# Expert rows in four transfers, an earlier second state-space chunk, and output weights side by side

### What does this kernel compute?

```python
h = A * h + u                                             # state-space scan over the tokens
y = einsum('lbn,dn->bld', hs, C_w) + x * D_param
logits = einsum('GSM,ME->GSE', x, router_w)               # router on the normalized tokens
dispatch, combine = _gating_top2(logits, C)               # top two experts, C = 140 slots per group
expert_inputs = einsum('GSEC,GSM->EGCM', dispatch, x)
layer_w0 = einsum('EGCM,EMH->EGCH', expert_inputs, w0)    # M = 256, H = 1368
layer_w1 = einsum('EGCM,EMH->EGCH', expert_inputs, w1)
hidden = gelu(layer_w0) * layer_w1
...                                                       # hidden @ wo (H -> M), weighted by combine, added to h
```

### What does the change do?

Three things change. The rows of a chunk of an expert come in four transfers in place of two: partitions 0 to 111 and the rest, for the first two tiles together and for the third. In the second chunk of the state-space stage (c = 1) ScalarE makes the high parts of the state and of the next normalized chunk ahead of the state norm, and VectorE makes their low parts and adds the first chunk's output ahead of the state statistics. The high and low parts of the output weights lie side by side in one tensor, so that one product of 512 columns gives high by high in the left half of a bank and high by low in the right half, and low by high adds to the left half. ScalarE then takes the right half times the gate, and VectorE joins it with the left half times the gate.

```diff
@@ -68,2 +68,3 @@
 BIG = 65536.0
+ROW_SPLIT = 112
 ROWS_PAD = 10144
@@ -235,5 +236,4 @@
         mlo = sbuf(ctx, "mlo", [P, NH, NC], F32R)
-        wohi = sbuf(ctx, "wohi", [P, NH, D], F32R)
+        wo2 = sbuf(ctx, "wo2", [P, NH, 2, D], F32R)
         gap0 = sbuf(ctx, "gap0", [P, 1232])
-        wolo = sbuf(ctx, "wolo", [P, NH, D], F32R)
         gap1 = sbuf(ctx, "gap1", [P, 800])
@@ -242,3 +242,5 @@
         ys_first = [sbuf(ctx, f"yf{i}", [SMAX, D]) for i in range(ST)]
-        gap4 = sbuf(ctx, "gap4", [P, 5096 - 1840 - ST * D])
+        gap4 = sbuf(ctx, "gap4", [P, 680])
+        yt = [sbuf(ctx, f"yt{i}", [SMAX, D]) for i in range(ST)]
+        gap5 = sbuf(ctx, "gap5", [P, 5096 - 1840 - 680 - 2 * ST * D])
         whi = sbuf(ctx, "whi", [P, 2 * KD, H], F32R)
@@ -288,3 +290,3 @@
         w_load wo_load w_hi w_lo wo_hi wo_lo row0 row1 row2 gx_ps gx_hi gx_lo meta
-        up_ps gl_done hm_done mhi_done mlo_done y_ps y_sb added0 added1 added2""".split()
+        up_ps gl_done hm_done mhi_done mlo_done y_ps y_low y_sb added0 added1 added2""".split()
         s = {n: sem(n) for n in names}
@@ -387,6 +389,8 @@
             ex = xrows.rearrange("(e r) n -> e r n", e=E)[bass.ds(e, 1)]
-            sp.dma_start(gr[j][0:a, 0:2, :],
-                         ex[:, c0:c0 + 2 * a, :].rearrange("e (t p) n -> (e p) t n", p=a)).then_inc(row_loaded[j], 16)
-            sp.dma_start(gr[j][0:last, 2, :],
-                         ex[:, c0 + 2 * a:c0 + n, :].rearrange("e p n -> (e p) n")).then_inc(row_loaded[j], 16)
+            for p0, p1 in ((0, ROW_SPLIT), (ROW_SPLIT, a)):
+                sp.dma_start(gr[j][p0:p1, 0:2, :],
+                             ex[:, c0:c0 + 2 * a, :].rearrange("e (t p) n -> (e p) t n", p=a)[p0:p1]).then_inc(row_loaded[j], 16)
+            for p0, p1 in ((0, ROW_SPLIT), (ROW_SPLIT, last)):
+                sp.dma_start(gr[j][p0:p1, 2, :],
+                             ex[:, c0 + 2 * a + p0:c0 + 2 * a + p1, :].rearrange("e p n -> (e p) n")).then_inc(row_loaded[j], 16)
 
@@ -864,3 +868,3 @@
 
-                pe.wait_ge(row_loaded[j], e * 32 + 32)
+                pe.wait_ge(row_loaded[j], e * 64 + 64)
                 if not first:
@@ -933,3 +937,3 @@
                         pe.wait_ge(s["y_sb"], q * ST + (ST, ST - 1, ST + 1)[t])
-                        o = O[0:a, (t % 2) * 512:(t % 2) * 512 + D]
+                        o = O[0:a, (t % 2) * 512:(t % 2) * 512 + 2 * D]
                         for i, (h0, hn) in enumerate(HT):
@@ -940,5 +944,4 @@
                             lh, ll = mhi[0:hn, i, a0:a0 + a], mlo[0:hn, i, a0:a0 + a]
-                            nc.tensor.matmul(o, lh, wohi[0:hn, i, :], start=i == 0, stop=False)
-                            nc.tensor.matmul(o, lh, wolo[0:hn, i, :], start=False, stop=False)
-                            ins = nc.tensor.matmul(o, ll, wohi[0:hn, i, :], start=False, stop=i == NH - 1)
+                            nc.tensor.matmul(o, lh, wo2[0:hn, i].rearrange("p c n -> p (c n)"), start=i == 0, stop=False)
+                            ins = nc.tensor.matmul(o[:, 0:D], ll, wo2[0:hn, i, 0, :], start=False, stop=i == NH - 1)
                         ins.then_inc(s["y_ps"], 1)
@@ -1113,5 +1116,9 @@
                 n = c + 2 * NCH
+                if c == 1:
+                    state_hi(c, u)
+                    act.wait_ge(s["so_ps"], c)
+                    ln_hi(act, n + 1, 1 - u)
                 if live(c, -2):
                     state_norm_act(act, n + 2, c + 2)
-                if c:
+                if c > 1:
                     state_hi(c, u)
@@ -1123,3 +1130,3 @@
                     rows_rstd(c - 2)
-                if c and live(c, -1):
+                if c > 1 and live(c, -1):
                     act.wait_ge(s["so_ps"], c)
@@ -1147,3 +1154,3 @@
                 hn = HT[i][1]
-                nc.scalar.activation(wohi[0:hn, i, :], wost[0:hn, i, :], ACT.Copy).then_inc(s["wo_hi"], 1)
+                nc.scalar.activation(wo2[0:hn, i, 0, :], wost[0:hn, i, :], ACT.Copy).then_inc(s["wo_hi"], 1)
 
@@ -1184,10 +1191,5 @@
                         act.wait_ge(s["meta"], q + 1)
-
-                        if first:
-                            if j == 2:
-                                act.wait_ge(added[t], 32)
-                        else:
-                            act.wait_ge(added[t], q * 16)
-                        nc.scalar.activation((ys_first if first and j == 1 else ys)[t][0:a, :], O[0:a, (t % 2) * 512:(t % 2) * 512 + D], ACT.Copy,
-                                             scale=gate[j][0:a, t:t + 1]).then_inc(s["y_sb"], 1)
+                        act.wait_ge(s["y_sb"], q * ST + t + 1)
+                        nc.scalar.activation(yt[t][0:a, :], O[0:a, (t % 2) * 512 + D:(t % 2) * 512 + 2 * D], ACT.Copy,
+                                             scale=gate[j][0:a, t:t + 1]).then_inc(s["y_low"], 1)
 
@@ -1549,4 +1551,9 @@
                     less_max((c - ROUTE + 1) // 2)
+                if c == 1:
+                    state_lo(c, u)
                 if live(c, 2):
                     rows_stats(c - 2)
+                if c == 1:
+                    ln_lo(dve, n + 1, 1 - u)
+                    add_out(c - 1)
                 if c in (1, 3):
@@ -1561,5 +1568,5 @@
                     choose((c - ROUTE + 1) // 2)
-                if c and live(c, -1):
+                if c > 1 and live(c, -1):
                     ln_lo(dve, n + 1, 1 - u)
-                if live(c, 1):
+                if c > 1 and live(c, 1):
                     add_out(c - 1)
@@ -1578,3 +1585,3 @@
 
-                dve.wait_ge(row_loaded[j], e * 32 + 32)
+                dve.wait_ge(row_loaded[j], e * 64 + 64)
 
@@ -1598,3 +1605,3 @@
                 dve.wait_ge(s["wo_hi"], e * NH + i + 1)
-                nc.vector.tensor_tensor(wolo[0:hn, i, :], wost[0:hn, i, :], wohi[0:hn, i, :].bitcast(F32),
+                nc.vector.tensor_tensor(wo2[0:hn, i, 1, :], wost[0:hn, i, :], wo2[0:hn, i, 0, :].bitcast(F32),
                                         ALU.subtract).then_inc(s["wo_lo"], 1)
@@ -1641,2 +1648,16 @@
 
+                    def join(t):
+                        a = slot_tiles(n)[t][1]
+                        dve.wait_ge(s["y_low"], q * ST + t + 1)
+                        if first:
+                            if j == 2:
+                                dve.wait_ge(added[t], 32)
+                        else:
+                            dve.wait_ge(added[t], q * 16)
+                        stand_alone(dve)
+                        nc.vector.scalar_tensor_tensor((ys_first if first and j == 1 else ys)[t][0:a, :],
+                                                       O[0:a, (t % 2) * 512:(t % 2) * 512 + D],
+                                                       gate[j][0:a, t:t + 1], yt[t][0:a, :],
+                                                       ALU.mult, ALU.add).then_inc(s["y_sb"], 1)
+
                     for i, (h0, hn) in enumerate(HT):
@@ -1659,3 +1680,7 @@
                         choose(LAST)
+                        join(0)
                         place(LAST, late_before)
+                    if first:
+                        for t in range(1 if j == 0 else 0, ST):
+                            join(t)
                     if j < NJ - 1:
@@ -1666,2 +1691,5 @@
                         take_meta(e + 1, 0)
+                    if not first:
+                        for t in range(ST):
+                            join(t)
```

### Where does the old version spend its time?

One profiled execution on the slowest core, in us unless ns is written; L12 is line 12 of the kernel. 1 busy time (PEld: TensorE's weight loads), 2 busy tenths in 40 slices (PEclk: granted clock), 3 DMA queues, 4 the chain that ended last, 5 costly groups with the idle time before them and its releaser, 6 DMA issues.

```text
span 1385.8 us, 27587 instructions
## 1 busy us (share of the span) xinstructions
PE 1331.8 (96%) x9634; PEld 1297.1 (94%) x9634; DVE 794.3 (57%) x1965; ACT 687.9 (50%) x1507; POOL 423.9 (31%) x410
## 2 busy tenths in 40 slices
PE   8989998999989899899999999999999999999997
PEld 8978887899989899899999999999999999999997
DVE  5688886788878887344444445445445445435432
ACT  4644544788867656344344344344334344434432
POOL 1476673211102877831111111111111111111111
PEclk9999999999999999899999999999999999999999
DMA  8393003000001232443212213202213202210100
GB/s 270 130 204 71 0 0 122 1 0 0 0 10 54 78 102 55 138 110 93 74 23 89 75 23 92 65 13 82 75 22 92 66 15 83 70 21 7 11 9 9
DMA packets 91190, 84.96 MB, mean 61 GB/s; under 512 B 41676, under 2 KB 82056, under 8 KB 90872
## 3 DMA queue, kind: packets, MB, share of 16 engines
q1 hardware_dynamic: 46296, 70.14, 16.6%
q0 software_dynamic: 44544, 13.22, 6.6%
q10 hardware_dynamic: 288, 0.79, 0.2%
HBM read 56.90 MB, written 32.56 MB: 65 GB/s over the span
## 4 chain that ended last, share of the span: by engine, by line
PE 60%; DMA 1%; issue 1%; POOL 1%; DVE 1%; ACT 0%; POOLq 0%; SPq 0%; DVEq 0%
PE S L579 7%; PE S L580 7%; PE S L581 7%; PE O L941 7%; PE O L943 6%; PE O L942 6%; PE R L579 6%; PE R L581 6%; PE R L580 6%; PE X L871 1%; POOL xrows L1745 1%; DMA gr<-xrows 1%; DMA xrows<-rows,slot 0%; DVE gxlo L1593 0%; ACT gxhi L1144 0%
## 5 line engine op out<-in xcount | busy, mean ns | idle before, releaser
L1769 POOL DMA_INDIRECT out_h<-ys,tix x69 | 146.1, 2118 | 635.6 <-ACT ys L1191 392.5
L1645 DVE TENSOR_TENSOR hm<-gl,S 128x374 f32<-128x374 f32 (+1 forms) x144 | 78.3, 544 | 330.2 <-ACT gl L1201 330.2
L941 PE MATMUL O<-wohi,mhi 128*124 128x256 f32 (+3 forms) x792 | 224.4, 283 | 0.0
L943 PE MATMUL O<-wohi,mlo 128*124 128x256 f32 (+3 forms) x792 | 222.3, 281 | 0.0
L942 PE MATMUL O<-wolo,mhi 128*124 128x256 f32 (+3 forms) x792 | 222.3, 281 | 0.0
L579 PE MATMUL S<-gxhi,whi 128*128 128x374 f32 (+3 forms) x576 | 193.7, 336 | 6.6 <-DVE gxlo L1593 5.8
L581 PE MATMUL S<-gxhi,wlo 128*128 128x374 f32 (+3 forms) x576 | 193.2, 335 | 0.0
L580 PE MATMUL S<-gxlo,whi 128*128 128x374 f32 (+3 forms) x576 | 193.1, 335 | 0.0
L579 PE MATMUL R<-gxhi,whi 128*128 128x374 f32 (+1 forms) x480 | 160.6, 335 | 0.0
L581 PE MATMUL R<-gxhi,wlo 128*128 128x374 f32 (+1 forms) x480 | 160.2, 334 | 0.0
L580 PE MATMUL R<-gxlo,whi 128*128 128x374 f32 (+1 forms) x480 | 160.1, 334 | 0.0
(11 more groups left out here) (269 smaller groups left out, 3276.3 us busy)
## 6 DMA issues: line engine op xcount, KB each, us to landing
wst<-in_w SPq DMA_DIRECT2D x16, 1368.0 KB, 8.9
wost<-in_wo SPq DMA_DIRECT2D x8, 1280.0 KB
xrows<-wst SPq DMA_DIRECT2D x1, 9275.0 KB, 49.8
pst<-in_patches SPq DMA_DIRECT2D x7, 864.0 KB, 5.9
out_h<-h SPq DMA_DIRECT2D x16, 276.0 KB
gr<-xrows SPq DMA_DIRECT2D x16, 258.8 KB
gr<-xrows SPq DMA_DIRECT2D x24, 128.4 KB
gr<-xrows SPq DMA_DIRECT2D x8, 256.7 KB
```

The lines of the kernel that those rows point to most:

```text
L941: nc.tensor.matmul(o, lh, wohi[0:hn, i, :], start=i == 0, stop=False)
L943: ins = nc.tensor.matmul(o, ll, wohi[0:hn, i, :], start=False, stop=i == NH - 1)
L1645: nc.vector.tensor_tensor(hm[i % 2][0:hn, 0:n], gl[i % 2][0:hn, 0:n], banks((S, R)[i % 2], n, hn)[:, 1, :], ALU.mult).then_inc(s["hm_done" ...
L1769: pool.indirect_dma_start(out=out, out_offset=bass.IndirectOffsetOnAxis(tix[j][0:a, t:t + 1], 0), in_=(ys_first if first and j == 1 else y ...
```

### How long did it take before?

| What | Value |
|---|---|
| time, median of three runs | 1386.86 us (1386.35 to 1389.06) |
| the profiled execution, time | 1387.57 us |
| the profiled execution, span | 1385.8 us |
| TensorE busy | 1331.8 us (96%) |
| VectorE / ScalarE / GpSimd busy | 794.3 (57%) / 687.9 (50%) / 423.9 us (31%) |
| chain that ended last, TensorE's share | 60% |
| output products (L941, L942, L943) | 792 each |
| weighing of an output tile (L1191) | 69 listed, 475 ns each |

### Faster or slower?

Run time went down by 0.67%.

The kernel became faster: 1378.52 us (median of four runs, 1376.98 to 1380.2) against 1387.86 us of before, measured beside it; a ratio of 0.9933 with a 95% interval of 0.9912 to 0.9953. The profiled execution took 1379.34 us with a span of 1377.5 us, 8.3 us under the 1385.8 us of before.

The account below looks back on a forecast made before the run. The prediction took TensorE, busy nearly all the time, to bound the kernel. It summed 1386.9 - 1.5 (output products) + 0.7 (join) - 2 (state-space chunk) - 4 (rows) = 1380 us, range 1374.5 to 1384.5.

Parts of the forecast that it names:

- The term for the state-space chunk: Second state-space chunk: moving high and low parts ahead of the statistics removes most of TensorE's 3.0 us wait; 2 us off.
- the one for the output products: Expert output products on TensorE: one 512-column product replaces two of three per group, over 792 groups; 1.5 us off.
- the term for the rows: First expert's second chunk: evenly divided transfers land earlier; 3 us of wait and 1 us of slow products off.
- The later experts: Row transfers of the experts after the first: they load far ahead and gain nothing.
- the 1 us for the slow products: First expert's second chunk: half-clock products behind the row wait (0.31 us instead of 0.172) give back 1 us.
- The join: VectorE's joining of output halves: has room except at the very end, where it stands behind the copy; 0.7 us added.
- almost nothing belongs to the instruction: Expert output products: time follows the columns at 0.459 ns each; at most some 7 us off if per-instruction nanoseconds disappear.
- everything behind the wait is driven by this chain: Second state-space chunk: what follows TensorE's wait for the low parts is driven by this chain; 2 us off.
- The way to the other side: Joins in VectorE's queue hold TensorE up 0.4 us in each of 24 chunks; about 1390 us; chance of slower 0.08.

### Why was the prediction right, and where three terms were off?

The forecast was 1380.0 us with a range of 1374.5 to 1384.5 us, and 1378.52 us were measured; direction, time and range held. That the sum came so near is partly luck. The term for the state-space chunk was 2 us too large and the one for the output products 2 us too small, and these two cancelled; the term for the rows was 2.6 us too small, and the kernel before, measured beside the new one, took 1.0 us more than the 1386.9 us from which the forecast was counted.

*The rows, forecast as 4 us off.* The prediction took off 3 us of TensorE's wait for the rows of the first expert's second chunk, and 1 us of the slow products behind it. The mechanism was right, the size too small: 6.6 us. This is the main cause of the result: with the four row transfers alone the kernel took 1382.31 us against 1388.41 us, and the stretches before and behind the start of the first expert's second chunk became 3.25 and 3.34 us shorter. Before, TensorE waited 3.07 us for these rows and then ran the transposes and 18 products at half clock (0.31 us a product in place of 0.17 us; granted clock 0.66 between 560 and 575 us). With four transfers the wait is gone and the granted clock in that stretch is 1.00. The later experts gained nothing, as forecast: 19 of their chunks took 663.69 us with two transfers and with four. The step that failed is the 1 us for the slow products. The prediction gives no reason for it; mine was that the idle time of almost 2 us while the rows are split would keep most of them slow. It did not: behind that idle time alone (1.85 to 1.93 us) the products ran at full clock in all three profiles with this division, so the full 3.3 us of the slow transposes and products came back. This was not certain, since an idle time of the same length one chunk later was followed by half clock in five of the eight profiles. Nor was there room to spare for the wait: in the new kernel the rows landed at 559.34 us, 0.3 us before TensorE started on them.

Why four transfers land earlier was tried in three ways, with one run each. Four transfers divided at partition 62 in place of 112 made it worse (wait 4.92 us, and 10.6 us from issue to landing in place of 8.8 us), so the number of transfers alone does not help. With the next expert's weights held back, two transfers of 125 and 124 partitions landed in 7.2 us and four, divided at 112, within 5.1 us; with the weights behind them two took 8.8 us and four 5.5 us. So the division of the partitions is worth 2.2 us without the weights and 3.3 us with them, and the crowd of weights costs two transfers 1.6 us and four 0.5 us. Holding the weights back alone left a wait of 1.45 us; dividing at 112 alone, with the weights behind, left none. The Trainium skill, DMA: Bandwidth & Descriptors, "Why a DMA increments its semaphore by 16 and not by 1", gives the rule that fits: a transfer uses the largest number of engines up to 16 that divides its partitions, so 112 uses 16, 125 uses 5, 124 uses 4 and 62 uses 2. The traces agree: 9 packets of 4 bytes came with the rows when two transfers moved alone and 57 when four did, which is 5 + 4 and 16 + 13 + 16 + 12 by that rule, and with the division at 62 exactly two row packets were in flight for 5.45 of the 8.36 us in which rows moved.

*The output weights, forecast as 1.5 us off and 0.7 us on.* With the weights side by side alone the kernel took 1385.41 us against 1388.41 us, a ratio of 0.998, and the period of the later experts' chunks went from 34.93 to 34.79 us: 4.4 ns for each of the 792 groups, 3.5 us in all, and 0.67 us more at the end. The join was sized well. The products' term was too small. The prediction read 0.1175 us for a product of 256 columns and 0.172 us for one of 374, the same 0.459 ns a column, and took it that almost nothing belongs to the instruction. By that proportion a product of 512 columns takes 0.235 us, and the pair the same 0.3525 us as the three products before; the 1.5 us came only of writing 0.234 and 0.351 us. The 0.1175 us was read over twelve distances of starts that are shown to 0.01 us. Whole output sections (means of three chunks) give 11.80 us for 33 groups of three and 11.66 us for 33 pairs, 0.358 and 0.353 us each, so a product less does save something by itself. Its weight load goes with it, and which of the two saved the time was not told apart. The Trainium skill, TensorE: Matmul & The Clock Gate, "Back-to-back issue gap", puts a fixed 2.5 ns on a product at full clock taken by itself, and says that in a stream of weight loads and products both set the spacing. By its 2.5 ns the 792 products fewer would give 2.0 us, an estimate; the 4.4 ns measured here decide. Nothing waited for the joins: the chunks' period fell by no less than the products gave.

*The second state-space chunk, forecast as 2 us off.* The prediction took 2 us off a wait of TensorE for the low parts that VectorE makes, by making them ahead of the statistics. It gave nothing: the reordering alone took 1387.35 us against 1388.41 us, ratio 0.9994 (0.9983 to 1.0004), and from the first scan to the last 111.01 us against 110.92 us. TensorE's longest wait there did fall from 2.6 to 0.8 us. The step that failed is that everything behind the wait is driven by this chain and so comes as much earlier. The statistics, which had stood ahead of a wait of VectorE (1.70 us) and so delayed nothing, now stood ahead of the next scan, TensorE waited 2.0 us one chunk later, and the granted clock fell to 0.79 in that stretch. The lead was 1.8 us at the third chunk's products, 0.57 us at the fourth scan and nothing at the fifth. That the clock took the last half microsecond is read from the two profiles with the reordering, not shown by a run of its own; in one of six profiles without it the clock fell in this stage too.

*The way to the other side*, 0.4 us a chunk from joins that hold VectorE and with it TensorE up, did not occur: the period was 34.79 us with the joins.

With the measured sizes the sum is 1387.9 - 6.6 - 3.5 + 0.7 - 0 = 1378.5 us.

### What carries over to other kernels?

A wait that disappears is only worth what the last consumer behind it gains: look at what ran inside the wait, and where in its engine's order it will stand afterwards. Where a transfer's landing ends a wait of TensorE, look at the partitions it moves and not only at its bytes; rows in pieces of 112 and the rest landed 2.2 us earlier here than in pieces of 125 and 124 when nothing else was queued, and 3.3 us earlier with the next weights behind them. Price a small saving per instruction from a whole section of a hundred, not from a dozen rows of rounded starts.

### What was not expected of the hardware?

The half clock behind the same wait comes and goes. At the first expert's third chunk TensorE idles about 1.9 us while its rows are split, in every kernel of this study. In five of the eight profiles, those of the kernels before and after among them, products ran at half clock behind it (granted clock 0.79 between 602 and 610 us before); with the four row transfers alone the stretch 598 to 612 us had a granted clock of 1.00 throughout, and the half clock came one expert later instead, where the next chunk took 27.07 us in place of 25.55 us. With the reordering of the state-space chunk alone it came at neither place, and behind the wait for the second chunk's rows it was shorter than before (granted clock 0.77 in place of 0.66 between 560 and 575 us); so the stretches up to the first expert's third chunk and from there to the second expert's second chunk were 1.2 and 1.5 us shorter there, which is the clock's doing and not the reordering's. A change of 1.5 us is of the size of a small gain.

The time up to the first state-space scan, which no kernel here changed, lay between 396.88 and 400.90 us in the eight profiles. Differences of a few tenths of a per cent in single executions therefore say little without marks inside the trace.
